# A vision tower with product-key experts: loop entry and last block reordered, and each tile's final sum given to ScalarE and GpSimd

## The edit

At the entry, the bias product is issued after the first half of the fold, and the first similarity adds its bias last instead of first; two pieces of `down` move ahead of the first similarity; VectorE takes tile 0's maxima in two halves, as they arrive, and builds tile 0's one-hot rows after tile 1's picks; the last six pieces of block 1's `down` move into block 0 or behind the similarities. In the blocks, ScalarE does one more gelu before it splits the features. The final sum leaves VectorE: ScalarE scales it out of PSUM into `expert_sum`, GpSimd adds the residual, and the store waits for GpSimd.

```diff
...
 NBLK = TOKENS // GT
-FOLD_AT, SIM_AT, TURN_FIRST, GATE, LAST_SIM = 7, 14, 7, 8, 14
+FOLD_AT, SIM_AT, TURN_FIRST, GATE, LAST_SIM = 7, 14, 5, 8, 14
+PRE, MID = 10, 13
 SHIFT, GROUP = 4, 4
...
-                    sp.wait_ge(s_of, T + 3)
+                    sp.wait_ge(s_fin, T + 1)
                     sp.dma_start(t["out"][:, bass.ds(T, 1) if not isinstance(T, int) else slice(T, T + 1), :],
...
+            def add_residual(i, r):
+                pool.wait_ge(s_of, 2 * i + r + 3)
+                pool.wait_ge(s_res[r], 16 * i + 16)
+                pool.tensor_tensor(res_row[r], expert_sum, res_row[r], ALU.add).then_inc(s_fin, 1)
...
                 exps_step(2 * i + 2)
+                if i:
+                    add_residual(i - 1, 1)
                 product_rests(i, par, 1)
+                add_residual(i, 0)
                 if i + 2 < NBLK:
...
             product_rests(NBLK - 1, 0, 0)
+            add_residual(NBLK - 2, 1)
             product_rests(NBLK - 1, 0, 1)
+            add_residual(NBLK - 1, 0)
+            add_residual(NBLK - 1, 1)
...
+            def copy_expert_sum(i, r):
+                T = 2 * i + r
+                act.wait_ge(s_o, T + 1)
+                if T:
+                    act.wait_ge(s_fin, T)
+                nc.scalar.activation(expert_sum, ps[:, 7, r * DIM:(r + 1) * DIM], ACT.Identity,
+                                     scale=out_scale[:, 0:1]).then_inc(s_of, 1)
...
-            act.wait_ge(s_bpe, 2)
+            act.wait_ge(s_bpe, 3)
             nc.scalar.activation(w_sim[:, :, :].rearrange("p c n -> p (c n)"), folded, ACT.Copy,
...
             copy_turned(0)
-            gelus(1, 1, TURN_FIRST, BQ)
             copy_sims(2, True)
+            gelus(1, 1, TURN_FIRST, PRE)
...
                 other = 1 - par
+                more = i + 1 < NBLK
                 product_parts(i, par, 0, 0, 4)
...
                 product_parts(i, par, 0, 4, 8)
-                if i + 1 < NBLK:
-                    copy_sims(2 * i + 3, True)
+                if i == 0:
+                    gelus(1, 1, PRE, MID)
+                if more:
+                    copy_sims(2 * i + 3, True, 0, 1)
+                if i:
+                    copy_expert_sum(i - 1, 1)
+                if more:
+                    copy_sims(2 * i + 3, True, 1, 2)
+                    copy_expert_sum(i, 0)
                 product_parts(i, par, 1, 0, 4)
-                if i and i + 1 < NBLK:
+                if i and more:
                     gelus(i + 1, other, 0, 1)
                 product_parts(i, par, 1, 4, 8)
+                if i and more:
+                    gelus(i + 1, other, 1, 2)
                 if i + 2 < NBLK:
                     split_features(feat_parts[par], par, 16 * (i // 2 + 2))
-                if i and i + 1 < NBLK:
-                    gelus(i + 1, other, 1, GATE)
-                if i + 1 < NBLK:
+                if i and more:
+                    gelus(i + 1, other, 2, GATE)
+                if more:
                     copy_turned(2 * i + 2)
-                if i and i + 1 < NBLK:
-                    gelus(i + 1, other, GATE, LAST_SIM)
+                    gelus(i + 1, other, GATE if i else MID, LAST_SIM)
                 if i + 2 < NBLK:
                     copy_sims(2 * i + 4, True, 0, 1)
-                if i and i + 1 < NBLK:
+                if more:
                     gelus(i + 1, other, LAST_SIM, BQ)
...
                     copy_sims(2 * i + 4, True, 1, 2)
+                if not more:
+                    copy_expert_sum(i, 0)
+                    copy_expert_sum(i, 1)
...
                                            keys_s[:, h, :], start=True, stop=True)
+                if c == 0:
+                    pe.wait_ge(s_b, 7)
+                    for n in range(2):
+                        bias_sum = nc.tensor.matmul(folded_bias[:, n * 512:(n + 1) * 512], flat_w[:, :],
+                                                    sims_odd[:, n * 512:(n + 1) * 512], start=True, stop=True)
+                    bias_sum.then_inc(s_bpe, 1)
             ins.then_inc(s_bpe, 1)
-            pe.wait_ge(s_b, 7)
-            for n in range(2):
-                ins = nc.tensor.matmul(folded_bias[:, n * 512:(n + 1) * 512], flat_w[:, :],
-                                       sims_odd[:, n * 512:(n + 1) * 512], start=True, stop=True)
-            ins.then_inc(s_bpe, 1)
+            down(0, feat_first, FOLD_AT, FOLD_AT + 2)
             pe.wait_ge(s_bact, 1)
...
-            def sim(i, par, r, n):
+            def sim_bias_parts(n, first):
+                return nc.tensor.matmul(ps[:, 6, :], part_ones[:, :], bias_parts[:, n * 512:(n + 1) * 512],
+                                        start=first, stop=not first)
+            def sim(i, par, r, n, bias_first=True):
...
                 bank6_free(turns, 2 * (2 * i + r) + n)
-                nc.tensor.matmul(ps[:, 6, :], part_ones[:, :], bias_parts[:, n * 512:(n + 1) * 512],
-                                 start=True, stop=False)
+                if bias_first:
+                    sim_bias_parts(n, True)
                 for c in range(DC):
...
                                            w_sim[:, c, n * 512:(n + 1) * 512],
-                                           start=False, stop=(c == DC - 1))
+                                           start=(c == 0 and not bias_first),
+                                           stop=(c == DC - 1 and bias_first))
+                if not bias_first:
+                    pe.wait_ge(s_bias, 2)
+                    pe.wait_ge(s_ones, 4)
+                    ins = sim_bias_parts(n, False)
                 ins.then_inc(s_sim, 1)
...
             pe.wait_ge(s_bias, 1)
-            pe.wait_ge(s_ones, 4)
-            sim(0, 0, 0, 0)
+            sim(0, 0, 0, 0, bias_first=False)
             sim(0, 0, 0, 1)
-            down(0, feat_first, FOLD_AT, SIM_AT)
+            down(0, feat_first, FOLD_AT + 2, SIM_AT)
             sim(0, 0, 1, 0)
...
             turn_picks(0, 0, 4)
-            down(1, feat_parts[1], TURN_FIRST, BQ)
...
             sim(1, 1, 0, 1)
+            down(1, feat_parts[1], TURN_FIRST, PRE)
...
                     up(i - 1, other, 1, 4, 16)
+                else:
+                    down(1, feat_parts[1], PRE, MID)
                 if more:
...
                     turn_picks(i + 1, 0, 4 * i + 8)
-                    if i:
-                        down(i + 1, feat_parts[other], GATE, LAST_SIM)
+                    down(i + 1, feat_parts[other], GATE if i else MID, LAST_SIM)
                 if i + 2 < NBLK:
                     sim(i + 2, par, 0, 0)
-                if i and more:
+                if more:
                     down(i + 1, feat_parts[other], LAST_SIM, BQ)
...
             link(V.tensor_tensor(out_scale[:, :], out_scale[:, :], powers[:, 1:2], ALU.mult))
-            dve.wait_ge(s_bpe, 3)
+            dve.wait_ge(s_bpe, 2)
             link(V.tensor_copy(bias_parts[:, :], folded_bias))
             link(V.tensor_tensor(sim_bias[:, :], folded_bias, bias_parts[:, :], ALU.subtract))
-            V.tensor_copy(bias_parts[32:64, :], sim_bias[32:64, :])
+            V.tensor_copy(bias_parts[32:64, :], sim_bias[32:64, :]).then_inc(s_bias, 1)
             link(V.tensor_copy(bias_parts[64:128, :], sim_bias[64:128, :]))
...
                 sims = sims2[T % 2]
-                dve.wait_ge(s_sims, 2 * T + 2)
+                dve.wait_ge(s_sims, 2 * T + (1 if T == 0 else 2))
                 take_wait()
                 for h in range(PH):
+                    if T == 0 and h == HEADS:
+                        dve.wait_ge(s_sims, 2)
+                        V.memset(spare_half[:, :], 0.0)
                     ins = V.max(top_v[:, h, :], sims[:, h * NKEYS:(h + 1) * NKEYS])
...
-            def top_pairs(par, lk, between=None):
+            def top_pairs(par, lk):
...
                     ins = V.max_index(pick[:, h, :], score[:, h, :], pair_sums[:, h, :])
-                if between is not None:
-                    final(*between)
                 lk(ins)
...
-            def final(i, r):
-                T = 2 * i + r
-                dve.wait_ge(s_o, T + 1)
-                dve.wait_ge(s_res[r], 16 * i + 16)
-                V.scalar_tensor_tensor(out=res_row[r], in0=ps[:, 7, r * DIM:(r + 1) * DIM],
-                                       scalar=out_scale[:, 0:1], in1=res_row[r], op0=ALU.mult,
-                                       op1=ALU.add).then_inc(s_of, 1)
...
                     top_keys(T + 2, lk)
-                    top_pairs(0, lk, (i - 1, 1) if i else None)
+                    top_pairs(0, lk)
                     experts(0, lk)
-                elif i:
-                    final(i - 1, 1)
                 hots(T + 1, lk)
...
                     experts(1, lk)
-                final(i, 0)
                 if more:
...
             weights(0, 0, lk)
-            hots(0, lk)
             top_pairs(1, lk)
             experts(1, lk)
+            hots(0, lk)
```

(6 more changed lines are left out.)

## The computation

```python
h = patches(x) @ W + b + pos                  # 64 images x 36 tokens, width 256
h = h + block(layernorm(h))                   # gated scan over the tokens and an MLP
y = layernorm(h)                              # what follows is the stage of the change
q = batchnorm(y @ w_q)                        # 2 halves x 8 heads x 128
sim = einsum(q, keys)                         # 64 keys in each half and head
sx, ix = top_k(sim[0], 8); sy, iy = top_k(sim[1], 8)
scores, pk = top_k(sx[..., :, None] + sy[..., None, :], 8)   # of 64 sums
indices = take(ix * 64 + iy, pk)              # 8 of 4096 experts in each of 8 heads
a = softmax(scores) * gelu(einsum(y, down_embed[indices]))
h = h + einsum(a, up_embed[indices])
```

## Where the time went without the edit

| | |
|---|---|
| time, median of 3 runs (lowest to highest) | 907.26 us (904.62 to 908.17) |
| profiled execution, its own time | 903.34 us |
| its span; granted TensorE clock, mean share of full speed | 901.5 us; 0.972 |
| busy: TensorE, VectorE, ScalarE, GpSimd | 817.4, 690.6, 319.4, 429.4 us |
| 360 to 426 us of the span, loop entry: TensorE, VectorE busy; clock | 37.41, 59.79 us of 66; 0.72 |
| 426 to 818 us, seven stretches of 56 us: TensorE, VectorE busy; clock | 52.65 to 54.78, 49.73 to 53.21 us; 1.00 |
| 426 to 902 us: TensorE's `down` waiting for the gelu | 11.2 us, 7 times |

### Profiler output for the unedited kernel

How to read it: one execution, slowest core, us unless ns; L and a number is a source line. 1 busy time by engine, 2 the same in 40 slices (tenths; PEclk the granted TensorE clock), 3 DMA queues, 4 the chain that set the end, 5 groups by cost and what they waited for, 6 DMA issues and landing times.

```text
span 901.5 us, 23223 instructions
## 1 busy us (share of the span) xinstructions
PE 817.4 (91%) x9479; PEld 646.6 (72%) x9504; DVE 690.6 (77%) x2397; ACT 319.4 (35%) x549; POOL 429.4 (48%) x247
## 2 busy tenths in 40 slices
PE   7989999989999799646989999999999999999868
PEld 5747778657788577433877777787778778778757
DVE  1767673766764477799999898988989988989960
ACT  0342311442312145323165163352460642534620
POOL 0121221122131042876776576658566856776632
PEclk9999999999999899767999999999999999999989
DMA  9900008500101410000000000000000000000000
GB/s 357 412 8 0 18 36 355 209 0 0 52 16 38 165 47 2 2 1 14 24 3 14 25 14 8 20 13 26 3 15 25 8 8 26 12 14 3 15 13 13
DMA packets 14259, 45.86 MB, mean 51 GB/s; under 512 B 1872, under 2 KB 10704, under 8 KB 12624
## 3 DMA queue, kind: packets, MB, share of 16 engines
q1 hardware_dynamic: 13152, 44.05, 12.8%
q10 hardware_dynamic: 1008, 0.42, 0.3%
HBM read 33.19 MB, written 11.27 MB: 49 GB/s over the span
## 4 chain that ended last, share of the span: by engine, by line
PE 74%; DVE 12%; issue 7%; ACT 4%; POOL 2%; DVEq 0%; POOLq 0%; ACTq 0%
PE ps L948 20%; PE ps L837 16%; PE ps L785 10%; PE ps L803 7%; PE ps L935 6%; PE ps L911 6%; DVE arena L1311 2%; PE ps L764 2%; ACT arena L660 2%; PE ps L866 2%; PE ps L748 1%; DVE top_i L1228 1%; POOL exps L526 1%; ACT arena L651 1%; PE ps L824 1%
## 5 line engine op out<-in xcount | busy, mean ns | idle before, releaser
L837 PE MATMUL ps<-arena 128*128 128x256 f16 x1728 | 197.8, 273 | 11.5 <-ACT arena L651 11.2
L948 PE MATMUL ps<-arena 128*128 128x256 f16 x1728 | 199.0, 274 | 2.5 <-issue 1.9
L837 PEld LDWEIGHTS ps<-arena 128*128 128x128 f16 x1728 | 165.9, 98 | 38.0 <-ACT arena L651 13.1
L948 PEld LDWEIGHTS ps<-arena 128*128 128x128 f16 x1728 | 166.1, 98 | 31.7 <-issue 11.7
L526 POOL TENSOR_TENSOR exps<-row_exp,exps_in 128x56 f32<-128x56 f32 x18 | 166.9, 9274 | 1.4
L541 POOL TENSOR_TENSOR arena<-arena 128x512 f16<-128x512 f32 x96 | 124.7, 1333 | 86.4 <-ACT arena L660 86.4
L651 ACT ACTIVATE arena<-ps,act_scale 128x512 f32<-128x512 f32 x144 | 98.1, 686 | 98.2 <-PE ps L837 98.0
L785 PE MATMUL ps<-arena 128*128 128x384 f32 x336 | 111.4, 488 | 4.4 <-ACT arena L594 4.4
L469 POOL TENSOR_TENSOR rstd<-var_eps,neg_half 128x3 f32<-128x3 f32 x24 | 20.5, 852 | 184.4 <-DVE var_eps L1057 184.4
L660 ACT ACTIVATE arena<-arena 128x512 f16<-128x512 f32 x96 | 66.6, 775 | 87.5 <-DVE arena L1325 87.2
L935 PEld LDWEIGHTS ps<-arena 64*128 64x128 f16 x4608 | 64.1, 94 | 45.5 <-issue 25.2
(11 more groups left out here) (140 smaller groups left out, 960.1 us busy)
## 6 DMA issues: line engine op xcount, KB each, us to landing
arena<-in_patches SPq DMA_DIRECT2D x4, 1152.0 KB, 13.3
arena<-in_up SPq DMA_DIRECT2D x1, 4096.0 KB, 28.2
up_parts_dram<-arena SPq DMA_DIRECT2D x1, 4096.0 KB, 12.0
arena<-in_down SPq DMA_DIRECT2D x1, 4096.0 KB, 12.8
arena<-up_parts_dram SPq DMA_DIRECT2D x1, 4096.0 KB, 12.0
arena<-in_patches SPq DMA_DIRECT2D x6, 384.0 KB, 15.2
resid_dram<-arena SPq DMA_DIRECT2D x6, 384.0 KB, 2.3
feat_dram<-arena SPq DMA_DIRECT2D x6, 384.0 KB, 2.8
```

Of the source, the lines that this page charges most:

```text
L837: ins = nc.tensor.matmul(ps[:, q % 2, b * GT:(b + 1) * GT], down_parts[:, 2 * q + b, w, c * EA:(c + 1) * EA], parts[:, x, c * GT:(c + 1) * ...
L948: ins = nc.tensor.matmul(ps[:, 7, r * DIM:(r + 1) * DIM], act_parts[:, par, b, r * P:(r + 1) * P, x], up_parts[:, b, w, :], start=(b == 0 ...
```

## Forecast, written ahead of the run

The prediction took TensorE to bound the steady blocks and VectorE the loop's entry, with TensorE waiting for VectorE in the last block. Its gains, 16.6 + 4.3 + 6.8 = 27.7 us, led to 880 us, range 870 to 893.

## Measured

New time over old: 0.9737, so faster.

The changed kernel takes 882.68 us (median of 4 runs, 881.33 to 885.11) where the kernel before takes 907.29 (4 runs): ratio 0.9737, 95% interval 0.9707 to 0.9766. The profiled execution took 882.6 us.

What follows compares the result with a forecast made beforehand.

Steps and rivals of the forecast that it cites:

- the loop entry: At the loop's entry, where VectorE bounds: an earlier start and covered waits were to gain 16.6 us.
- the steady blocks: In the blocks TensorE bounds: the gelu ahead of the feature split was to gain 4.3 us over seven waits.
- the last block: In the last block: taking the previous tile's sum out of VectorE's order was to gain 6.8 us net.
- the first maxima: Loop entry: with the bias product earlier and VectorE starting on half a tile, they were to end 6.1 us sooner.
- the one-hot rows' new place: Loop entry: tile 0's one-hot rows behind the second tile's pairs were to cover VectorE waits of 6.0 and 4.5 us.
- the waits of 6.0 and 4.5 us: Loop entry: VectorE's waits for the first turned picks (6.0 us) and GpSimd's power (4.5 us), both to be covered.
- the 0.62 us split: Steady blocks: the gelu passes ScalarE's feature split, taking about 0.6 us from each of seven TensorE waits totalling 11.2 us.
- The rival: Blocks: GpSimd's addition, behind a later power, holds ScalarE's copies some 4 us in each of eight; about 912 us; slower 0.03.
- TensorE's 7.7 us wait: Last block: TensorE's wait after VectorE idles 9.38 us for the previous tile's sum before building one-hot rows; forecast to go.
- the longer pair at the end: Last block: the final ScalarE and GpSimd pair was estimated to cost 0.9 us more.

## Afterwards

### Why the prediction held, and where its sum was off

The forecast was 880 us with 870 to 893; measured 882.68. In the order of the kernel it gave the loop entry 16.6 us, the steady blocks 4.3 and the last block 6.8; the traces show 15.87, 3.87 and 2.16. Their sum, 21.9 us, is 5.8 short of the 27.7 forecast; the medians came closer, with 24.6, partly because the profiled execution of before was a quick one.

**The main cause is the loop entry.** VectorE bounds that stretch (in the changed kernel it is busy 58.66 of the last 60.70 us of it), and the change starts it sooner and takes two waits out of its chain. The stretch, from the fold to block 1's first spread, went from 124.04 to 108.17 us, and with the entry's part of the change alone the kernel went from 905.37 to 889.25 us. Inside it, the forecast let the first maxima end 6.1 us sooner; from the fold's start they end 6.6 sooner (24.9 to 18.35 us). For the one-hot rows' new place it counted the waits of 6.0 and 4.5 us, 10.5 together; with the rows put back at the old place, the waits that returned were 3.4 and 4.5 us, the stretch grew by 7.0, and the other parts of the entry alone had shortened it by 8.9. So the total was right, its division was not: the earlier start and the reordered TensorE work already shorten the first of the two waits.

**The blocks were right in mechanism; their size is not settled.** The forecast took only the 0.62 us split out of each of TensorE's seven gelu waits, not the whole 11.2 us, since ScalarE's product copies stay ahead of the gelu: 4.3 us. The seven waits fell from 11.2 to 8.1 us, and to 7.4 with the moved sum and the earlier gelu alone; without these two parts, on the new entry, they were 11.5. The stretch itself is a weak witness: with the same code in the blocks it took 423.18 us in the changed kernel, 425.34 in the one with the last rests cut and 431.36 in the one with the one-hot rows put back, with the old code 427.05 and 426.31. That VectorE no longer does the sums is not seen as a gain of its own in the blocks, where TensorE is the bound. The rival, GpSimd's addition coming so late that ScalarE is held, did not happen: in one block the addition ends 3.2 us before ScalarE's next copy starts, and no wait of ScalarE there is put down to GpSimd.

**The last block was the mis-sized term: 6.8 us forecast, 2.16 measured.** The forecast was that without the sum in VectorE's order TensorE's 7.7 us wait for the one-hot rows goes, less 0.9 us for the longer pair at the end. The wait fell only to 2.98 us. The failed step is the tacit one that the one-hot rows take as long there as before. Started earlier, they fell beside GpSimd's rests (the subtractions for the second f16 part of the products), and the two held each other up: 14.1 us against 8.4 for VectorE's seven instructions, 10.68 against 4.98 for four rests. With those rests cut to 1/32 the seven took 9.7 us and the wait was gone, though TensorE's sum and ScalarE's copies still ran beside them.

The Trainium skill, SBUF — State Buffer, section "Who interferes with whom", states that a VectorE instruction with two SBUF inputs contends with a GpSimd instruction that reads SBUF. The Trainium skill, SBUF — State Buffer, section "Summary: rules for kernel authors", adds that the second one to issue blocks until the first finishes. The alternating rows agree: each of the first five VectorE instructions is about 1 us longer than alone, and in the run with the cut rests a small GpSimd instruction waits out a VectorE instruction of 4.43 us.

This could have been seen in the trace of before. There the rests ran from 851 to 861 us and VectorE was free from 855, so one-hot rows started then would meet them; and in the blocks one VectorE instruction with two inputs, 0.69 us by itself at the entry, took 1.48 us in the median of its 18 and, for one, 1.68 us beside the rests that ran from 426.59 to 431.60 us:

```profile
321.44 0.69 DVE L1223 TENSOR_TENSOR arena<-top_v 128x512 f32<-128x512 f32 x1
...
430.47 1.68 DVE L1223 TENSOR_TENSOR arena<-top_v 128x512 f32<-128x512 f32 x1
```

The rest of the shortfall, 1.7 us, came behind the wait. From the last spread's start the changed kernel took 31.96 us to the end against 29.38: the spread 0.51 us more, TensorE's sum of the block's first tile 1.23 more (granted clock 0.89 in that stretch against 1.00), and from the last sum's start 14.16 against 13.32, the 0.84 us that the pair on ScalarE and GpSimd costs. That last price was forecast, as 0.9; the other two, 1.74 together, were not.

**What stays open** is how much of the total the moved sum and the earlier gelu are worth together: 1.2 us alone on the old entry (interval none to 5), about 7 us on the new one, 5.3 by the stretches of the traces with the new entry (426.31 to 423.18 and 53.93 to 51.78 us). Why the clock came back later in the changed kernel's last block is open as well.

### What to carry to other kernels

When a step is moved earlier to hide it, look at what will then run beside it on another engine, and cost it by rows where the two already overlap, as the 0.69 and 1.68 us above. At a loop's entry, follow the one engine that is nearly always busy: what was taken out of its chain came through almost whole here, 15.87 of 16.6 us. A wait for an engine that still has a queue of work shrinks only by the work that moves out from ahead, 3.1 of 11.2 us here.

### What was not expected of the hardware

GpSimd's 9.27 us power did not slow VectorE's two-input instructions beside it, though its subtractions did. In the changed kernel the second one-hot instruction takes 1.22 us within the power's time and 2.30 us beside the rests (above); the largest, which starts 3.1 us before the power ends, takes 4.42 us, and 5.39 beside the rests.

```profile
336.14 9.27 POOL L530 TENSOR_TENSOR exps<-row_exp,exps_in 128x56 f32<-128x56 f32 x1
...
341.10 1.22 DVE L1355 TENSOR_TENSOR arena<-iota_row,turned 128x2048 f16<-128x2048 f16 x1
342.35 4.42 DVE L1356 TENSOR_TENSOR arena<-iota_row,turned 128x8192 f16<-128x8192 f16 x1
```

TensorE's clock fell in the last block even without the long wait. Stretches of the changed kernel and of the one with the cut rests (us, busy time and instructions of each engine, granted clock, DMA share, GB/s): after the 2.98 us wait the stretch shows 0.66, between full speed and the half level of 1.2 GHz; in the other, the sum before the spread shows 0.86 after an idle time of 1.28 us, and the spread 1.00. The lower clock cost that sum 1.50 us (11.06 against 9.56 for 86 matmuls), half of the 2.98 us that the vanished wait gave.

```profile
848.70:855.00 6.30, 6.00 (x266) 4.56 (x267) 5.84 (x8) 3.65 (x6) 3.49 (x4) 0.66 0.16 47
855.00:866.50 11.50, 10.89 (x89) 9.04 (x87) 1.41 (x2) 2.43 (x4) 7.06 (x7) 0.89 0.01 1
```

```profile
837.80:848.78 10.98, 10.98 (x86) 9.08 (x87) 9.41 (x7) 1.74 (x3) 8.25 (x5) 0.86 0.01 1
848.78:854.50 5.72, 5.03 (x266) 4.18 (x265) 3.93 (x6) 3.65 (x6) 3.75 (x4) 1.00 0.18 52
```
